# Layer-normed x of tiles 6 to 15: turned by a transposing DMA instead of by TensorE

### Which function is being tuned?

```python
x = x + tanh(g_xattn) * xattn(layernorm(x), token_ids, ctx, ctx, ctx)   # x: 2048 rows of 512
x = x + tanh(g_ffn) * ffn_int8(layernorm(x), weight, bias)              # weight: 512 x 512
# xattn, for each row with its expert e = min(id // 6250, 3):
#   g = silu(h @ W[e].T); u = h @ W[e].T; y = (g * u) @ W[e]
# ffn_int8: rows of x and of weight are scaled by their largest magnitude and rounded to -128..127,
#   the integer product is scaled back, and bias is added
```

### Which lines change?

Tiles 0 to 5 are handled as before. For tiles 6 to 15 the order of turning and splitting is swapped. ScalarE copies the normalized x to fp16 as it lies (x_nat, high half), VectorE subtracts to get the low half, and SyncE issues one transposing DMA for both halves, from x_nat (128 x 1024 fp16, 256 KB, two buffers) to x_t. The first product of such a tile waits for that DMA. The norm of these tiles is done in step t - 3 in place of t - 2, and the reads that lead to it likewise a step earlier, so that step 3 has two norms (tiles 5 and 6). ScalarE's copy of the int8 weight in step 5 goes ahead of the norm in that step.

```diff
+        x_t = sb("x_t", [P, T, 2, D], f16)
+        x_nat = [sb(f"x_nat{b}", [P, 2, D], f16) for b in range(2)]
...
+        BY_DMA = 6
+        def normed_at(s):
+            return [t for t in range(BY_DVE, T) if s == t - (2 if t < BY_DMA else 3)]
...
+        def wait_x_turned(eng, t):
+            n = t - BY_DMA
+            eng.wait_ge(x_turned[n % 4], 16 * (n // 4 + 1))
...
+            for t in range(BY_DMA, T):                                    # SyncE
+                sp.wait_ge(R["xln"], t - BY_DMA + 1)
+                sp.dma_start_transpose(x_t[:, t, :, :].rearrange("p two (k i) -> p (two k) i", i=P),
+                                       x_nat[t % 2][:, :, :].rearrange("p two d -> p (two d)"))\
+                  .then_inc(x_turned[(t - BY_DMA) % 4], 16)
...
             def x_high(t):                                                # ScalarE
+                else:
+                    act.wait_ge(R["xn"], t + 1)
+                    if t - 2 >= BY_DMA:
+                        wait_x_turned(act, t - 2)
+                    act.activation(x_nat[t % 2][:, 0, :], xn[t % 2][:, :], ACT.Copy).then_inc(R["xhn"], 1)
...
-                if 0 < s < T - 1:
+                if 0 < s < BY_DMA - 1:
                     x_high(s + 1)
...
+                if s == 5:
+                    ffn_ints(0)
...
-                if BY_DVE <= s + 2 < T:
-                    x_norm(s + 2)
-                if BY_DVE <= s + 3 < T:
-                    x_square(s + 3)
-                if BY_DVE <= s + 4 < T:
-                    x_sum(s + 4)
+                for t in normed_at(s):
+                    x_norm(t)
+                for t in normed_at(s + 1):
+                    x_square(t)
+                for t in normed_at(s):
+                    if t >= BY_DMA:
+                        x_high(t)
+                for t in normed_at(s + 2):
+                    x_sum(t)
...
             def first_product(j, e):                                      # TensorE
-                pe.wait_ge(R["xlo"], min(j, T - 1) + 1)
+                if j < BY_DMA:
+                    pe.wait_ge(R["xlo"], j + 1)
+                elif j < T:
+                    wait_x_turned(pe, j)
...
-                if 0 < s < T - 1:
+                if 0 < s < BY_DMA - 1:
                     turn_x(s + 1)
...
             def x_low(t):                                                 # VectorE
+                    dve.tensor_tensor(x_nat[t % 2][:, 1, :], xn[t % 2][:, :], x_nat[t % 2][:, 0, :], ALU.subtract)\
+                       .then_inc(R["xln"], 1)
...
-                if s + 1 < T:
+                if s + 1 < BY_DMA:
                     x_low(s + 1)
+                for t in normed_at(s - 1):
+                    if t >= BY_DMA:
+                        x_low(t)
```

More of the change, by code:

```diff
@@ L128, in routed_swiglu_and_int8_ffn @@
         xg = sb("xg", [P, T, D], f32)
-        xhi = sb("xhi", [P, T, D], f16)
-        xlo = sb("xlo", [P, T, D], f16)
+        x_t = sb("x_t", [P, T, 2, D], f16)
+        x_nat = [sb(f"x_nat{b}", [P, 2, D], f16) for b in range(2)]
         bn1 = sb("bn1", [P, T, 6], f32)
@@ L181, in routed_swiglu_and_int8_ffn @@
         scattered = [sem(f"scattered{b}") for b in range(4)]
+        x_turned = [sem(f"x_turned{b}") for b in range(4)]
         consts = sem("consts")
@@ L200, in routed_swiglu_and_int8_ffn @@
         ffn_ready, step_ready, bias_ready = sem("ffn_ready"), sem("step_ready"), sem("bias_ready")
-        names = ("bn1 mv1 sum1 nm1 sq1 ve1 rs1 nmrs1 xn xT xhi xlo h silu a aT ahi alo y x1 bn2 mv2 ve2 rs2 xc amax m127 rtot "
+        names = ("bn1 mv1 sum1 nm1 sq1 ve1 rs1 nmrs1 xn xT xhi xlo xhn xln h silu a aT ahi alo y x1 bn2 mv2 ve2 rs2 xc amax m127 rtot "
                  "t tT q acc xs yt x1b o")
@@ L351, in _ @@
                     biased(s - 5)
-                if s + 2 < T:
+                if s + 2 < BY_DVE:
                     x_rstd(s + 2)
-                if s + 2 < BY_DVE:
                     x_norm(s + 2)
+                for t in normed_at(s):
+                    x_rstd(t)
                 for t in (6 + 3 * s, 7 + 3 * s, 8 + 3 * s):
@@ L425, in x_norm @@
                 act.wait_ge(R["nmrs1"], t - BY_DVE + 1)
-                after(act, R["xT"], t - 1)
+                after(act, R["xlo"], min(t - 1, BY_DMA))
+                after(act, R["xln"], t - 1 - BY_DMA)
                 act.activation(xn[t % 2][:, :], xg[:, t, :], ACT.Identity, bias=nmrs1[:, t:t + 1],
@@ L430, in x_high @@
             def x_high(t):
-                act.wait_ge(R["xT"], t + 1)
-                act.activation(xhi[:, t, :], ps_x[:, :], ACT.Copy).then_inc(R["xhi"], 1)
+                if t < BY_DMA:
+                    act.wait_ge(R["xT"], t + 1)
+                    act.activation(x_t[:, t, 0, :], ps_x[:, :], ACT.Copy).then_inc(R["xhi"], 1)
+                else:
[3 more added lines that the diff above has]
+                    act.activation(x_nat[t % 2][:, 0, :], xn[t % 2][:, :], ACT.Copy).then_inc(R["xhn"], 1)
             def silu(j):
@@ L492, in _ @@
                     silu(s)
+                if s == 5:
+                    ffn_ints(0)
+                    ffn_ints(1)
+                    act.wait_ge(ffn_turned, 3)
+                    act.wait_ge(gate_neg, 1)
+                    act.activation(step_row[:, :], ps_acc, ACT.Copy, scale=gates[:, 4:5]).then_inc(step_ready, 1)
                 if s == 0:
@@ L511, in _ @@
                        .then_inc(bias_ready, 1)
[L512 to L517, removed]
             a_high(J - 1)
@@ L596, in first_product @@
                 b = j % 2
-                e0, x0 = e * WCOLS, (j - e) * D
+                e0, x0 = e * WCOLS, (j - e) * 2 * D
                 pe.wait_ge(unit_lo, 2 * min(j, E - 1) + 2)
-                pe.wait_ge(R["xlo"], min(j, T - 1) + 1)
+                if j < BY_DMA:
+                    pe.wait_ge(R["xlo"], j + 1)
+                elif j < T:
+                    wait_x_turned(pe, j)
                 after(pe, R["alo"], j - 1)
@@ L603, in first_product @@
                     hi, lo = (w_at(e0, part, k, 0, D) for part in range(2))
-                    x_hi = xhi[:, :, :].rearrange("p t d -> p (t d)")[:, bass.ds(x0 + k * P, P)]
-                    x_lo = xlo[:, :, :].rearrange("p t d -> p (t d)")[:, bass.ds(x0 + k * P, P)]
+                    x_hi, x_lo = (x_t[:, :, :, :].rearrange("p t two d -> p (t two d)")
+                                  [:, bass.ds(x0 + part * D + k * P, P)] for part in range(2))
                     pe.matmul(to, x_hi, hi, start=(k == 0), stop=False)
@@ L882, in x_low @@
             def x_low(t):
-                dve.wait_ge(R["xhi"], t + 1)
-                dve.tensor_tensor(xlo[:, t, :], ps_x[:, :], xhi[:, t, :], ALU.subtract).then_inc(R["xlo"], 1)
+                if t < BY_DMA:
+                    dve.wait_ge(R["xhi"], t + 1)
+                else:
+                    dve.wait_ge(R["xhn"], t - BY_DMA + 1)
+                if t < BY_DMA:
+                    dve.tensor_tensor(x_t[:, t, 1, :], ps_x[:, :], x_t[:, t, 0, :], ALU.subtract)\
+                       .then_inc(R["xlo"], 1)
+                else:
+                    dve.tensor_tensor(x_nat[t % 2][:, 1, :], xn[t % 2][:, :], x_nat[t % 2][:, 0, :], ALU.subtract)\
+                       .then_inc(R["xln"], 1)
             def first_scales():
@@ L1061, in _ @@
                     x1_stats(s - 5)
-                if BY_DVE <= s + 2 < T:
-                    x_var(s + 2)
+                for t in normed_at(s):
+                    x_var(t)
                 if 0 < s < J:
@@ L1068, in _ @@
                     norm(2)
-                if s + 1 < T:
+                if s + 1 < BY_DMA:
                     x_low(s + 1)
+                for t in normed_at(s - 1):
+                    if t >= BY_DMA:
+                        x_low(t)
                 if s + 2 < BY_DVE:
                     x_stats(s + 2)
-                if BY_DVE <= s + 3 < T:
-                    x_mean(s + 3)
+                for t in normed_at(s + 1):
+                    x_mean(t)
                 if 0 <= s - 5 < T:
@@ L1089, in _ @@
                     pair_scales()
-                if BY_DVE <= s + 2 < T:
-                    x_shift(s + 2)
+                for t in normed_at(s):
+                    x_shift(t)
                 if s == 0:
```

### What did one profiled run look like?

How to read it: one execution, slowest core, us unless ns; L and a number is a source line. 1 busy time by engine, 2 the same in 40 slices (tenths; PEclk the granted TensorE clock), 3 DMA queues, 4 the chain that set the end, 5 groups by cost and what they waited for, 6 DMA issues and landing times.

```text
span 174.4 us, 3145 instructions
## 1 busy us (share of the span) xinstructions
PE 156.3 (90%) x890; PEld 85.7 (49%) x890; DVE 127.2 (73%) x328; ACT 99.7 (57%) x173; POOL 106.2 (61%) x138
## 2 busy tenths in 40 slices
PE   6697666999899999999999999999999999999900
PEld 1384353555454555545545455454554554556400
DVE  3767968588486938888697786976878768789940
ACT  7856688265872878767759577573623523432300
POOL 5356447747428515496595875967759659565650
PEclk9999997899999999999999999999999999999985
DMA  5827978563400000001101011010010110111031
GB/s 193 285 54 201 367 231 302 179 180 80 137 31 0 0 4 0 0 6 60 60 0 60 6 60 60 0 66 23 37 60 4 60 60 0 64 60 62 2 120 60
DMA packets 5808, 14.10 MB, mean 81 GB/s; under 512 B 1056, under 2 KB 1056, under 8 KB 5792
## 3 DMA queue, kind: packets, MB, share of 16 engines
q0 software_dynamic: 2560, 8.39, 14.4%
q1 hardware_dynamic: 3088, 5.51, 9.0%
q10 hardware_dynamic: 144, 0.01, 0.1%
HBM read 9.71 MB, written 4.19 MB: 80 GB/s over the span
## 4 chain that ended last, share of the span: by engine, by line
PE 66%; DVE 6%; POOL 5%; issue 2%; ACT 2%; DVEq 0%; POOLq 0%; ACTq 0%
PE ps_h L606 9%; PE ps_h L608 9%; PE ps_h L607 9%; PE ps_ya L629 7%; PE ps_ya L628 7%; PE ps_ya L627 7%; PE ps_ya L670 6%; PE ps_h L579 4%; PE ps_x L579 4%; PE ps_q L657 2%; POOL out_dram L335 2%; POOL ffn_round L346 2%; DVE ffn_max L1048 1%; PE ps_u L559 1%; ACT xn L427 1%
## 5 line engine op out<-in xcount | busy, mean ns | idle before, releaser
L312 POOL TENSOR_TENSOR ctx_sb<-xg,bias_row 128x512 f32<-128x512 f32 x16 | 20.3, 1268 | 26.7 <-DVE xg L965 26.7
L606 PE MATMUL ps_h<-wt,xhi 128*128 (+1 forms) x76 | 29.6, 389 | 1.5 <-DVE xlo L884 1.5
L608 PE MATMUL ps_h<-wt,xhi 128*128 (+1 forms) x76 | 29.5, 388 | 0.0
L607 PE MATMUL ps_h<-wt,xlo 128*128 (+1 forms) x76 | 29.4, 387 | 0.0
L627 PE MATMUL ps_ya<-wt,ahi 128*128 (+1 forms) x72 | 27.3, 379 | 0.2 <-DVE alo L1016 0.2
L628 PE MATMUL ps_ya<-wt,alo 128*128 (+1 forms) x72 | 27.3, 379 | 0.0
L629 PE MATMUL ps_ya<-wt,ahi 128*128 (+1 forms) x72 | 27.3, 379 | 0.0
L965 DVE SCALAR_TENSOR_TENSOR xg<-ps_ya,y_coef,xg 128x512 f32 (+1 forms) x18 | 13.5, 750 | 17.5 <-PE ps_ya L629 16.6
L451 ACT ACTIVATE ahi<-ps_h 128x512 f16<-128x512 f32 x19 | 11.2, 591 | 17.9 <-PE ps_h L579 17.9
L335 POOL DMA_INDIRECT out_dram<-ctx_sb,row_of x16 | 16.8, 1048 | 6.2 <-DVE ctx_sb L1044 3.5
L444 ACT ACTIVATE sil<-ps_h,inv_h_bits 128x512 f32<-128x512 f32 x17 | 11.7, 689 | 15.4 <-PE ps_h L608 15.4
(11 more groups left out here) (173 smaller groups left out, 318.1 us busy)
## 6 DMA issues: line engine op xcount, KB each, us to landing
ctx_sb<-in_ctx_dram SPq DMA_DIRECT2D x3, 1024.0 KB, 8.1
ctx_sb<-in_ctx_dram SPq DMA_DIRECT2D x2, 512.0 KB, 3.8
ffn_sb<-in_L_ffn_weight_dram SPq DMA_DIRECT2D x1, 1024.0 KB, 5.5
xg<-in_x_dram,row_of POOLq DMA_INDIRECT x16, 3.6
bias_in<-in_L_ffn_bias_dram SPq DMA_DIRECT2D x1, 256.0 KB, 6.4
out_dram<-ctx_sb,row_of POOLq DMA_INDIRECT x16, 2.8
ids<-in_itok_BxS_dram ACTq DMA_DIRECT2D x1, 8.0 KB, 3.0
gates<-in_g_xattn_dram SPq DMA_DIRECT2D x1, 0.5 KB, 6.7
```

What stands on the lines that cost most here:

```text
L312: gp.tensor_tensor(x1b[i % 3], xg[:, i, :], bias_row[:, :], ALU.add).then_inc(R["x1b"], 1)
L606: pe.matmul(to, x_hi, hi, start=(k == 0), stop=False)
L607: pe.matmul(to, x_lo, hi, start=False, stop=False)
L608: mm = pe.matmul(to, x_hi, lo, start=False, stop=(k == K - 1))
```

### What were the times without the change?

| | before |
|---|---|
| median of 3 runs | 176.21 us (176.11 to 177.17) |
| the profiled execution's own time | 176.11 us |
| its span in the profile | 174.4 us |
| PE (TensorE) busy | 156.3 us, 90% |
| DVE (VectorE) busy | 127.2 us, 73% |
| ACT (ScalarE) busy | 99.7 us, 57% |
| POOL (GpSimd) busy | 106.2 us, 61% |
| mean busy share of the DMA engines from 87 us on | about a tenth |

### What did the forecast say?

TensorE was taken to bound the kernel; ten turns at 0.45 us (4.5 us) plus the 0.29 us stall at tile 6 gave a 4.8 us gain, so 171.4 us, range 169.8 to 175.0 us.

### Faster or slower?

The kernel now needs 2.9% less time.

The kernel with the change takes 171.2 us (median of 4 runs, 170.4 to 171.84) against 176.61 us before (4 runs, 176.11 to 177.17): ratio 0.9705, 95% interval 0.9658 to 0.9752. Run again beside the experiments it took 172.06 us against 176.65 us (ratio 0.9781, 0.9706 to 0.9856). The profiled spans are 174.4 us before and 170.1 and 169.6 us after, 4.3 and 4.8 us less, where the medians differ by 5.4 and 4.6 us. Runs of the kernel before reach from 175.0 to 177.9 us, so the size of the gain is read from the traces, step by step. Medians are over all runs of a kernel; ratios and intervals leave out the few runs in a slower state of the chip.

The account below looks back on a forecast made before the run.

Parts of the forecast that it names:

- 0.45 us a turn, 4.5 us for ten: Tiles 6 to 15: each turn leaving TensorE shortens the end by 7.15 - 6.70 = 0.45 us, 4.5 us in all.
- The stall at tile 6, 0.29 us: Tile 6's norm stands behind GpSimd's int8 weight scaling; its turn starts 0.29 us late, which the change should remove.
- The DMA hides: Transposing DMA of 256 KB, needed some 11 us after issue, may take twice a plain load's 3.8 us and hide.
- The feared case: DMA queue turns blocks singly, 11.4 us a tile: nine steps wait 4.7 us, about 214 us; slower by over 1%: 0.17.
- VectorE and ScalarE fit into 6.70 us: Steps of the loop: loads stay near 5.7 us (VectorE) and 5.0 us (ScalarE), leaving VectorE 1.0 us of slack.

### Why was the prediction right, and where its sum was not?

The change was forecast at 171.4 us (169.8 to 175.0), a gain of 4.8 us; it took 171.2 us, and 172.06 us when run again, 5.4 and 4.6 us under the kernel before. In the steps of the loop the gain is 4.14 us. Main cause of the gain: TensorE is the engine that is never idle in the steady part, and ten turns of x have left it. With the change in place and ten dummy turns of four transposes each put back on TensorE, on which nothing depends, the kernel took 176.25 us against 176.65 us before (ratio 0.9956, interval 0.9904 to 1.0009), and its steady step went from 6.70 back to 7.15 us. With the order of the norms changed alone, and no DMA, it took 176.84 us. With the DMA but every norm left in step t - 2 as before ("norm not ahead" below) it took 171.68 us.

Lengths of the loop's steps, us, measured from one turn of the activations to the next in each profile:

| stretch (times of the kernel before) | before | change | order only | DMA, norm not ahead | change with dummy turns |
|---|---|---|---|---|---|
| 42.99 to 49.80 | 6.81 | 7.72 | 7.72 | 6.81 | 7.72 |
| 49.80 to 56.25 | 6.45 | 6.12 | 6.12 | 6.41 | 6.12 |
| 56.25 to 64.62 (tile 6's turn) | 8.37 | 7.42 | 7.86 | 7.43 | 7.86 |
| 64.62 to 71.77 | 7.15 | 6.92 | 7.15 | 6.70 | 7.15 |
| 71.77 to 135.64 (8 turns) | 63.87 | 60.33 | 63.87 | 60.33 | 63.88 |
| sum | 92.65 | 88.51 | 92.72 | 87.68 | 92.73 |

Point by point:

- **0.45 us a turn, 4.5 us for ten: right for nine.** The price was the length of a step with a turn less that of one without. The eight steady turns gave 63.87 - 60.33 = 3.54 us, 0.44 us each, and tile 6's another 0.44. The tenth gave 0.23 us (7.15 to 6.92), where the kernel with the norm not ahead gave the full 0.45 (6.70): by the timeline ScalarE, behind after the copy of the int8 weight, began the first int8 tile at 66.83 us and TensorE's int8 product, next in its order, began at 67.58 us, about 0.2 us after the first product's last matmul would have let it. The kernel with the norm not ahead has the same copy in the same place and loses nothing there, so this 0.22 us goes with the early norm too. All ten gave 4.2 us.
- **The stall at tile 6, 0.29 us: under-sized.** It was 0.51 us (8.37 - 7.86, the order changed alone). The timeline of the kernel before, tile 5's turn and tile 6's, shows why:

```profile
49.80 0.60 PE L579 MATMUL ps_h<-ident,sil 128*128 128x128 f32 x4
50.23 0.60 PE L579 MATMUL ps_x<-ident,xn 128*128 128x128 f32 x4
50.67 0.38 PE L606 MATMUL ps_h<-wt,xhi 128*128 x1
...
56.25 0.60 PE L579 MATMUL ps_h<-ident,sil 128*128 128x128 f32 x4
...
57.14 0.66 PE L579 MATMUL ps_x<-ident,xn 128*128 128x128 f32 x4 [0.29 <-ACT xn L427]
...
57.63 0.38 PE L606 MATMUL ps_h<-wt,xhi 128*128 x1
```

  Idle time counts from the end of the record before, and these records overlap. From start to start, tile 5's turn follows the turn of the activations by 0.43 us and tile 6's by 0.89, and what comes next follows after 0.44 and 0.49 us: 0.51 us in all. The DMA alone, with the norm not ahead, removes the stall as well (that stretch takes 7.43 us), since no turn waits for the norm any more.
- **The step that was missing: two norms come due at once.** Where the norms move a step ahead, one step must do two of each part. The prediction asked whether ScalarE's load fits into the mean step, and not what happens in that step. Timeline of the kernel after, ScalarE's two squares and what stands behind them:

```profile
43.78 0.71 ACT L439 ACTIVATE unread<-xg,nm 128x512 bf16<-128x512 f32 x1
...
44.67 0.72 ACT L439 ACTIVATE unread<-xg,nm 128x512 bf16<-128x512 f32 x1
...
46.61 0.57 ACT L476 ACTIVATE ahi<-ps_h 128x512 f16<-128x512 f32 x1
...
47.22 0.69 DVE L1055 TENSOR_TENSOR alo<-ps_h,ahi 128x512 f16<-128x512 f32 x1 [1.55 <-ACT ahi L476]
...
47.97 0.39 PE L658 MATMUL ps_ya<-wt,ahi 128*128 x1 [0.80 <-DVE alo L1055]
```

  And of the kernel before, where one square stands there:

```profile
43.91 0.71 ACT L421 ACTIVATE unread<-xg,nm 128x512 bf16<-128x512 f32 x1
...
45.84 0.57 ACT L451 ACTIVATE ahi<-ps_h 128x512 f16<-128x512 f32 x1
...
47.20 0.39 PE L627 MATMUL ps_ya<-wt,ahi 128*128 x1
```

  The high half of the activations starts 3.76 us into the step (46.61 - 42.85), for 2.85 before (45.84 - 42.99), the low half follows, and the second product starts 0.80 us late. That step costs 0.91 us and the next gives 0.33 back: 0.58 us net. It is the same in the kernel with the dummy turns, in the one with the order changed alone and in the second run of the change, and absent where the norm stays in step t - 2. Against that last kernel, which differs from the change in the early norm alone, the early norm costs 0.83 us of the loop in all (88.51 for 87.68), the 0.22 us of the tenth turn among them. Terms as measured: 4.2 + 0.5 - 0.6 = 4.1 us, against 4.8. The forecast time was met within the scatter of the runs, not because each term was right: that the first median lies 0.2 us from it is in part luck, as 5.4 us between the medians is more than the 4.3 us between the spans.
- **The DMA hides: right, and with more room than was claimed.** It was put at up to twice 3.8 us; it lands in 2.8 us. With the norm not moved ahead, and so a whole step less room, there were still 0.8 to 1.1 us to spare and TensorE never waited. The feared case, blocks turned one after another at 11.4 us a tile, did not occur. The Trainium skill, "VectorE: DVE Perf Modes", section "The three transpose paths", gives 1309 ns for a DMA turn of one 128x128 bf16 block; this tile has eight, and eight in a row would be an estimated 10.5 us. The trace has 2.8 us from issue to landing, so the figure of one block is not to be multiplied by their number here.
- **VectorE and ScalarE fit into 6.70 us: right.** VectorE works 5.62 us and ScalarE 4.92 us of the steady step. Reading fp32 from SBUF in place of PSUM costs VectorE 0.68 us as before, and ScalarE 0.61 us for 0.60.

### What carries over to other kernels?

When one engine is busy without a gap, price the work taken off it as the length of a step with it less that of one without; and check it by putting dummy work back, which separates the engine's time from the waits. When a stage is moved a step ahead, look at the one step that then holds two of it, on every engine that has a part in it: the mean load says nothing about it. A transposing DMA of 128 x 1024 fp16 from SBUF to SBUF took 2.7 to 3.1 us to land, and its issue held the queue of SyncE for 1.2 us; in the kernel with the norm not ahead a lead of 3.6 to 4.0 us, from issue to first use, was enough.

### What did the runs show of the hardware?

GpSimd's work rose with the change though its instructions did not change. Timeline of the kernel after, VectorE's low half beside GpSimd's small power operation (128 x 1):

```profile
87.20 0.68 DVE L922 TENSOR_TENSOR x_nat<-xn,x_nat 128x512 f16<-128x512 f32 x1
...
87.36 0.93 POOL L339 TENSOR_TENSOR rs<-ve,half 128x1 f32<-128x1 f32 x1
```

The same place in the kernel before:

```profile
95.97 0.68 DVE L884 TENSOR_TENSOR xlo<-ps_x,xhi 128x512 f16<-128x512 f32 x1
...
96.14 0.54 POOL L322 TENSOR_TENSOR rs<-ve,half 128x1 f32<-128x1 f32 x1
```

It took 0.93 us where it took 0.54 us before, when VectorE's subtraction read one operand from PSUM. The scaling of the int8 weight likewise: its four operations take 0.68 us each before; after, one of them took 1.19 us, and the four together, from 53.27 us on, 3.19 us for 2.68, with such a subtraction from 54.55 to 55.23 us beside them. The reverse is seen too: with the dummy turns, VectorE's 128 x 1 product of two SBUF columns took 0.48 us, for 0.15 in the kernel before, where it came behind a GpSimd operation of 0.69 us that had begun 0.21 us earlier:

```profile
91.39 0.69 POOL L334 TENSOR_SCALAR ctx_sb<-ctx_sb,rtot 128x512 f32<-128x512 f32 x1
91.60 0.48 DVE L914 TENSOR_TENSOR nmrs<-nm,rs 128x1 f32<-128x1 f32 x1
```

The Trainium skill, "SBUF — State Buffer", section "Who interferes with whom", states that a VectorE instruction with two inputs in SBUF contends with a GpSimd instruction that reads SBUF, that the second to issue waits, and which that is depends on the order. The trace agrees in both directions. GpSimd's operation grew by 0.39 us, less than the 0.52 us that VectorE's subtraction still had to run when it began (the times of GpSimd's records are rough). It cost nothing here that shows: GpSimd has 5.72 us of work in a step of 6.70 us, and TensorE is busy all of that step. This was read from the traces and not tested by itself.
